# The last normalisation inside the layers' block, with scale and residual in one VectorE operation

## What was changed

`last_norm` is gone. Its work is appended to the program of each engine in `layers`, inside the same program block. The products go to the first 128 columns of the three large PSUM tiles, and each waits for its own block's `x_ready`. VectorE inverts the root and then multiplies by it and adds `x1` in one `scalar_tensor_tensor`; GpSimd has no part any more. The three stores stay one per block, now on SyncE's program of the same program block.

```diff
--- before.py
+++ after.py
@@ -81,8 +81,7 @@
         weights = Weights(nc, ctx, wqkv_in, scales_in, wo_in, w1_in, b1_in, w2_in, cols_in, window_in, rope_in)
         kept = Kept(nc, ctx)
         linear_attention(nc, x_in, wqv_in, lin_w_in, square_in, weights, kept, x1, x0T, xT, square, center_w, eps)
-        layers(nc, weights, kept, x0T, xT, ident, mean_w, center_w, eps)
-        last_norm(nc, x1, xT, center_w, eps, out)
+        layers(nc, weights, kept, x1, x0T, xT, ident, mean_w, center_w, eps, out)
 
 
 class Weights:
@@ -605,7 +604,7 @@
                     pool.memset(kept.vwin[:, :, NW // 2 + f, :, :, :], 0.0)
 
 
-def layers(nc, weights, kept, x0T, xT, ident, mean_w, center_w, eps):
+def layers(nc, weights, kept, x1, x0T, xT, ident, mean_w, center_w, eps, out):
 
     with ExitStack() as ctx:
         def sb(name, shape):
@@ -664,6 +663,9 @@
             "maxed max_taken summed inverted weighted residual1 hatted gated x_ready "
             "q_folded k_folded q_added q_scaled k_added k_scaled"
         ).split()
+        y = sb("y", [P, GRID, P])
+        norm = Norm(nc, ctx, "ln_last", eps[:, 0:1], GRID, 1)
+        turned, added, stored = sem("turned"), sem("added"), sem("stored")
         S = {name: sem(name) for name in names}
         S.update(tables_loaded=weights.tables_loaded)
         block = ctx.enter_context(nc.Block())
@@ -723,6 +725,10 @@
 
         def heads_of(half):
             return slice(half * HEADS // 2, (half + 1) * HEADS // 2)
+
+        def centred(k):
+
+            return (tiles[0][:, 0:P], tiles[1][:, 0:P], tiles[2][:, 0:P])[k].unsqueeze(1)
 
         def wait_free(pe, use, n):
 
@@ -772,6 +778,11 @@
                     sp.wait_ge(S["down_done"], n - HALO)
                     weights.load_w2(sp, layer + 1)
 
+            for k in range(GRID):
+                sp.wait_ge(added, k + 1)
+                sp.dma_start(out[k * P:(k + 1) * P, :], y[:, k, :]).then_inc(stored, 16)
+            sp.wait_ge(stored, 16 * GRID)
+
         @block.tensor
         def _(pe):
             def project(n, k, use, c):
@@ -963,6 +974,11 @@
                     turn_probs(m - 1, 1)
                     attend(m - 1, 0)
 
+            for k in range(GRID):
+                pe.wait_ge(S["x_ready"], BLOCKS - HALO - GRID + k + 1)
+                pe.matmul(centred(k)[:, 0, :], xT[:, LAYERS % 2, 1 + k * P:1 + (k + 1) * P], center_w[:, :],
+                          start=True, stop=True).then_inc(turned, 1)
+
         @block.scalar
         def _(act):
             def stage(n):
@@ -1145,6 +1161,11 @@
                     copy_probs(m - 1, 1)
                 if has(m):
                     copy_v(m, 0)
+
+            for k in range(GRID):
+                act.wait_ge(turned, k + 1)
+                norm.square(act, k, centred(k))
+                norm.root(act, k)
 
         @block.vector
         def _(dve):
@@ -1344,6 +1365,14 @@
                 if has(m):
                     polish(m)
 
+            for k in range(GRID):
+                rstd = norm.rstd[:, k:k + 1]
+                dve.wait_ge(norm.rooted, k + 1)
+                dve.reciprocal(rstd, norm.std[:, k:k + 1]).then_inc(norm.inverted, 1)
+                dve.wait_ge(norm.inverted, k + 1)
+                dve.scalar_tensor_tensor(out=y[:, k, :], in0=centred(k)[:, 0, :], scalar=rstd, in1=x1[:, HALO + k, :],
+                                         op0=ALU.mult, op1=ALU.add).then_inc(added, 1)
+
         @block.gpsimd
         def _(pool):
             def tables(n):
@@ -1394,52 +1423,6 @@
                 if has(m):
                     fold(m, 1, "k")
                     fold(m, 0, "q")
-
-
-def last_norm(nc, x1, xT, center_w, eps, out):
-
-    with ExitStack() as ctx:
-        y = ctx.enter_context(nc.sbuf_tensor("y", [P, GRID, P], F32))
-        ps = ctx.enter_context(nc.psum_tensor("ps_last", [P, GRID, 512], F32))
-        turned = ctx.enter_context(nc.semaphore("turned"))
-        added = ctx.enter_context(nc.semaphore("added"))
-        stored = ctx.enter_context(nc.semaphore("stored"))
-        norm = Norm(nc, ctx, "ln_last", eps[:, 0:1], GRID, 1)
-        block = ctx.enter_context(nc.Block())
-
-        def centred(n):
-            return ps[:, n:n + 1, 0:P]
-
-        @block.tensor
-        def _(pe):
-            for n in range(GRID):
-                pe.matmul(ps[:, n, 0:P], xT[:, LAYERS % 2, 1 + n * P:1 + (n + 1) * P], center_w[:, :],
-                          start=True, stop=True).then_inc(turned, 1)
-
-        @block.scalar
-        def _(act):
-            for i in range(GRID):
-                act.wait_ge(turned, i + 1)
-                norm.square(act, i, centred(i))
-                norm.root(act, i)
-
-        @block.vector
-        def _(dve):
-            for i in range(GRID):
-                norm.scale(dve, i, centred(i), y[:, i:i + 1, :])
-
-        @block.gpsimd
-        def _(pool):
-            for n in range(GRID):
-                pool.wait_ge(norm.done, n + 1)
-                pool.tensor_tensor(y[:, n, :], y[:, n, :], x1[:, HALO + n, :], ALU.add).then_inc(added, 1)
-
-        @block.sync
-        def _(sp):
-            for n in range(GRID):
-                sp.wait_ge(added, n + 1)
-                sp.dma_start(out[n * P:(n + 1) * P, :], y[:, n, :]).then_inc(stored, 16)
-            sp.wait_ge(stored, 16 * GRID)
 
 
 # ---- launch: the host lays the inputs out, in the types they come in ----
```

## What the kernel has to compute

```python
def _layernorm(x, axis=-1, eps=1e-05):
    m = jnp.mean(x, axis=axis, keepdims=True)
    v = jnp.var(x, axis=axis, keepdims=True)
    return (x - m) / jnp.sqrt(v + eps)
...
    x = x + _layernorm(_L0_attn_ref(_layernorm(x, axis=-1), L0_attn_Wq, L0_attn_Wv, L0_attn_q_norm_w, L0_attn_v_norm_w), axis=-1)
    x = x + _layernorm(_L0_ffn_ref(_layernorm(x, axis=-1), L0_ffn_Wqkv, L0_ffn_q_scale, L0_ffn_k_scale, L0_ffn_Wo, L0_ffn_ln_g, L0_ffn_ln_b, L0_ffn_W1, L0_ffn_b1, L0_ffn_W2, L0_ffn_b2), axis=-1)
    return x
```

## Where the time went without the edit

| what | before |
|---|---|
| time, median | 445.2 us |
| time, lowest | 445.14 us |
| the profiled execution's own time | 443.86 us |
| span of its slowest core (core 6) | 442.0 us |
| spans of the eight cores | 439.9 to 442.0 us |
| TensorE busy (matmul) | 387.3 us, 88% |
| VectorE, ScalarE, GpSimd busy | 73%, 69%, 65% |

### Profiler output for the unedited kernel

One profiled execution on the slowest core, in us unless ns is written; L12 is line 12 of the kernel. 1 busy time (PEld: TensorE's weight loads), 2 busy tenths in 40 slices (PEclk: granted clock), 3 DMA queues, 4 the chain that ended last, 5 costly groups with the idle time before them and its releaser, 6 DMA issues. The chain is left out here.

```text
span 442.0 us, 11462 instructions; the slowest of 8 cores (439.9 to 442.0 us)
## 1 busy us (share of the span) xinstructions
PE 387.3 (88%) x4118; PEld 275.0 (62%) x4118; DVE 320.8 (73%) x786; ACT 306.2 (69%) x686; POOL 289.4 (65%) x281
## 2 busy tenths in 40 slices
PE   1682759999999999999999999999999999998755
PEld 1341336677667767766776766676676777676644
DVE  4766578978678787868778786877878696785522
ACT  4426436578777787877778787777778787776743
POOL 9664498976586867657686765768686666866001
PEclk9986689999999999999999999999999999999995
DMA  5970040340635414462426344073541404133100
GB/s 161 285 254 1 1 96 18 80 97 2 147 113 125 108 38 93 148 144 62 85 49 190 83 111 96 6 174 96 125 105 28 98 3 95 26 74 72 26 1 18
DMA packets 94061, 39.06 MB, mean 88 GB/s; under 512 B 82104, under 2 KB 92086, under 8 KB 93238
## 3 DMA queue, kind: packets, MB, share of 16 engines
q1 hardware_dynamic: 93574, 37.82, 34.9%
q10 hardware_dynamic: 432, 0.52, 0.4%
HBM read 18.21 MB, written 0.20 MB: 42 GB/s over the span
## 5 line engine op out<-in xcount | busy, mean ns | idle before, releaser
L1371 POOL TENSOR_TENSOR squares<-squares 128x512 f32<-128x512 f32 x76 | 76.3, 1004 | 66.8 <-ACT squares L993 63.9
L784 PE MATMUL tile<-wqkv,xs 128*128 128x512 f32 x228 | 116.6, 612 | 2.8 <-ACT xs L976 1.7
L1378 POOL TENSOR_TENSOR rot<-rot,root 128x512 f32<-128x512 f32 x76 | 76.9, 1043 | 37.6 <-DVE root L1202 37.6
L1360 POOL TENSOR_TENSOR rot<-rot,rot_sin 128x512 f32<-128x512 f32 x76 | 94.5, 1277 | 0.0
L1156 DVE TENSOR_TENSOR rot<-tile,table 128x512 f32<-128x512 f32 x76 | 52.2, 687 | 40.8 <-ACT squares L993 38.3
L1168 DVE TENSOR_TENSOR rot_sin<-tile,table 128x256 f32<-128x256 f32 x152 | 56.6, 414 | 0.0
L784 PEld LDWEIGHTS tile<-wqkv,xs 128*128 128x128 f32 x228 | 37.6, 197 | 17.5 <-issue 13.2
L794 PE MATMUL tile<-square,rot 128*128 128x128 f32 x304 | 44.0, 279 | 4.6 <-POOL rot L1378 4.6
L993 ACT ACTIVATE squares<-tile 128x512 f32<-128x512 f32 x76 | 43.1, 593 | 6.9 <-PE tile L784 6.5
L794 PE MATMUL tile<-square,probs 128*128 128x128 f32 x304 | 44.1, 278 | 4.1 <-ACT probs L1012 0.7
L794 PEld LDWEIGHTS tile<-square,probs 128*128 128x128 f32 x304 | 33.4, 141 | 22.7 <-issue 15.9
(11 more groups left out here) (134 smaller groups left out, 679.5 us busy)
## 6 DMA issues: line engine op xcount, KB each, us to landing
vwin<-vtok SPq DMA_DIRECT2D x114, 128.0 KB, 3.0
wqkv<-in_wqkv SPq DMA_DIRECT2D x6, 1536.0 KB, 9.8
vwin<-vtok SPq DMA_DIRECT2D x76, 64.0 KB, 2.3
wo<-in_wo SPq DMA_DIRECT2D x6, 512.0 KB, 5.1
w<-in_w SPq DMA_DIRECT2D x6, 341.0 KB, 3.1
scales<-in_scales SPq DMA_DIRECT2D x1, 768.0 KB
w<-in_w SPq DMA_DIRECT2D x12, 64.0 KB
x<-in_x SPq DMA_DIRECT2D x4, 128.0 KB, 5.3
```

The costliest lines, as they stand in the source:

```text
L784: pe.matmul(dst[:, c * 512:(c + 1) * 512], xs1[:, n % 2, :], wqkv[:, layer % 2, k * INNER + c * 512:k * INNER + (c + 1) * 512], start=True ...
L1360: pool.tensor_tensor(r, r, rot_sin[:, k, heads_of(half), :, :].rearrange("p h a d -> p (h a d)"), ALU.add)\
L1371: pool.tensor_tensor(kept_part, kept_part, added_part, ALU.add).then_inc(S[f"{use}_folded"], 1)
L1378: pool.tensor_tensor(r, r, bcast(root[:, n % 2, heads], 2, DH), ALU.mult)\
```

## On the chip

About level: a run takes 0.4% less time than it did.

| what | before | after |
|---|---|---|
| time, median (6 runs each) | 445.0 us | 443.08 us |
| time, lowest | 443.96 us | 442.39 us |
| ratio, with its 95% interval | | 0.996 (0.9945 to 0.9975) |
| the profiled execution's own time | 443.86 us | 443.17 us |
| span of its slowest core | 442.0 us (core 6) | 441.4 us (core 3) |

The ratio makes 1.8 us less of 445 (1.1 to 2.4 us). That is faster beyond the uncertainty, and within 2%. One of the six runs of each kernel was a slow one (472.28 and 466.15 us), and the ratio goes by the other five.

The account below looks back on a forecast made before the run. The prediction took the last 6 us of 442 as one chain without overlap. An earlier start (0.7) plus the fused operation (0.45) gave 1.15 us less; with perhaps 0.1 us for a block's closing, 445.2 goes to 444.0 us, range 443.0 to 445.1.

Parts of the forecast that it names:

- step 2: Start of the tail: the first centring product and ScalarE's first square come about 0.7 us earlier.
- Only the last microseconds change: Last 6 us of 442: one chain from last down product to store, nothing overlapping; everything ahead of 435 us stays.
- The third product waits for the residual at no loss: Third centring product needs the last residual at 436.01; the first two hold TensorE until about 436.7, so no loss.
- The fused operation saves 0.45 us: End of the chain: last reciprocal to end of add takes 0.55 us instead of 1.0, saving 0.45 us.
- ScalarE's table is in place already: Tail's squares on ScalarE: its table is already loaded, so it takes the first square earlier and keeps its pace.
- a second table load or a shifted stream: Merged program: ScalarE reloads its table (some 1.3 us) or earlier steps shift by a microsecond; time 445.6 us.
- The 0.1 us for the closing of a program block: End of one program block: an unseen closing of perhaps 0.1 us on either side of the sum.

## Afterwards

### Why the prediction was right, and which of its terms was too small

The main cause of the measured outcome (443.08 us against 445.0, ratio 0.996, 95% interval 0.9945 to 0.9975) is a shorter tail: from the start of the last down product to the end of the last sum 6.27 us before, 4.73 us after, 1.54 us less. Three parts make it up, each shown by a run:

- 0.83 us, since two of the three centring products no longer wait for the last residual. With the merged kernel made to wait for it with all three, the first square came at +3.12 us instead of +2.29 (counted from the start of the last down product), and the kernel took 444.03 us. Of these, some 0.45 us are the distance in that run from the end of the down product (+1.84) to the start of the first centring product (+2.29), and the rest, 0.37 us, is the restart of TensorE (step 2 below).
- 0.24 us, since no program block ends ahead of the products: in that same run the first square came at +3.12 us instead of +3.36, and the product started 0.06 us after the residual's end instead of 0.33 us.
- 0.47 us, since the last add is part of VectorE's operation. With the add given back to GpSimd and all else as after, the last sum ended at +5.21 instead of +4.74, and the kernel took 443.68 us; with this part alone the last sum ended at +5.80 instead of +6.27, and the kernel took 444.11 us against 444.85.

The prediction, step by step:

1. Only the last microseconds change, and they are one chain in which nothing overlaps. Right in what it was used for (the first two blocks' scales and adds do run beside ScalarE's next squares, and only the third is exposed): the last down product starts at 432.9 us before and 433.0 us after on the mean of the eight cores, and what follows the last sum is 1.9 to 2.0 us in both.
2. The first centring product starts 0.7 us earlier, and the first square follows by as much. The mechanism was right and the size too small: the square came 1.07 us earlier. The 0.7 us were the distance from the old start of the product to the end of the down product, and the new product was thought to need as long as the old one from its start to the square, 0.81 us. But that old product started on an idle TensorE, and its weight load stood in the open. After the change TensorE never stops: the weights are loaded from 0.42 us before the down product's end, and the square comes 0.46 us after that end (436.47 to 436.93). In the run where all three products waited for the residual, start to square was 0.83 us again. The missing 0.37 us are the restart of TensorE; how much of them is the weight load and how much the start of the product itself, no run separates.
3. The third product waits for the residual at no loss. Right: ScalarE takes its three squares in steps of 0.60 and 0.58 us before and after alike.
4. The fused operation saves 0.45 us. Measured 0.47 us (the rows it was read from give 1.02 less 0.55), with its own duration at 0.35 us as taken from the same operation elsewhere in the profile.
5. ScalarE's table is in place already; a second table load or a shifted stream could eat the gain. Neither came: the last table load starts 0.62 us after the down product's start and takes 1.28 us, before and after. But it was close to setting the pace. On the slowest core it ends 0.39 us ahead of the first square. On the one core whose clock was up (core 6 of the kernel after) the square follows it at once, with no wait for TensorE:

```profile
433.97 1.28 ACT L1082 ACT_TABLE_LOAD   x1
...
435.26 0.28 ACT L184 ACTIVATE ln_last_sq<-tile 128x128 f32<-128x128 f32 x1
```

The sum was 1.15 us with a time of 444.0 us and a range of 443.0 to 445.1; the tail gave 1.54 us, the median was 443.08 us, just above the lower bound. Three of the six runs lie below it (442.39, 442.76 and 442.99 us), so that the median lies inside is in part luck. The 0.1 us for the closing of a program block rests on no row: the crossing was already in the 0.7 us, and measured 0.24 us. And 0.2 us of the distance to 444.0 are not the change: the kernel before took 445.0 us this time, where the sum starts from 445.2. What lies between the 1.54 us of the tail and the 1.8 us of the ratio is within its interval (1.1 to 2.4 us). The run with the fused operation alone also fell by more than its tail (0.9 us against 0.47), again within the interval, and no mean start of the last down product in the profiles is earlier than the 432.9 us of before (433.0 to 433.5 us). The spans of all eight cores, over the same executions as the ratios, say more. Their mean is 441.24 us before, 440.73 with the fused operation alone (0.51 less, where the tail gave 0.47), 440.26 merged with GpSimd adding (0.98, tail 1.06), 440.46 merged with all products behind the last residual (0.78, tail 0.71) and 439.79 after (1.45, tail 1.54; five executions, taken apart from the others). Each of these means is known to about 0.1 us, so nothing is left that would have to be gained ahead of the tail. The time goes by the slowest core, and there the mean fell by more, from 442.94 to 441.14 us: the slowest core stood 1.70 us above the mean of the eight before and 1.35 us after. Why it stands closer is open.

The restart fits what the Trainium skill says in "TensorE: Matmul & The Clock Gate", section "Architectural detail: the array is 16× 32×32, not 1× 128×128": TensorE's queue can pull a weight load ahead of products in flight. The trace agrees: the centring weights start to load 0.42 us before the down product ends. The Trainium skill, "Perfetto Trace Analysis", section "Tensor Engine Instruction (MATMUL, LD_WEIGHTS)", adds that a product's end in the trace is an estimate. The parts above are counted between starts, and by ScalarE's first square in place of the product's end. The 0.42, 0.45 and 0.46 us lean on the end of the down product, which the start of VectorE's residual, 0.04 us behind it, bears out.

### What to carry to other kernels

When a tail is moved into the block of the work ahead of it, don't shift its old timeline to the new start: an operation that used to restart an idle engine loses that restart too (0.37 of 1.07 us here, at the lower clock), so count to the first consumer, and look what else that consumer has to finish first: here a table load, 0.39 us short of being the limit. Of several blocks' tails only what the last block can't hide counts, here one hand-over with its add (0.47 us of a chain of three). And a program block's end waits for every engine, so that work put ahead of it is only free while it is not the last to finish.

### What the runs showed of the hardware that was not expected

TensorE's granted clock falls just ahead of the tail, on the slowest core of every kernel here. The kernel before, slowest core, busy time by stretches (columns: stretch, its length, busy us and instructions of PE, PEld, DVE, ACT, POOL, then the granted clock, DMA share and GB/s):

```profile
423.00:426.00 3.00, 2.02 (x16) 1.86 (x16) 0.29 (x1) 0.51 (x2) 0.00 (x0) 1.00 0.00 0
426.00:429.00 3.00, 0.87 (x4) 0.59 (x4) 0.34 (x3) 1.70 (x7) 0.00 (x0) 1.00 0.00 0
429.00:432.00 3.00, 1.71 (x7) 1.52 (x8) 0.58 (x3) 1.54 (x2) 0.00 (x0) 0.64 0.00 0
432.00:435.00 3.00, 3.00 (x13) 2.44 (x13) 1.05 (x3) 1.69 (x4) 0.00 (x0) 0.50 0.00 0
435.00:438.00 3.00, 2.25 (x8) 1.69 (x8) 0.48 (x2) 1.51 (x6) 0.00 (x0) 0.50 0.00 0
```

TensorE is busy for 0.87 us of the three from 426, and then the granted clock goes to 0.50 (1.2 of 2.4 GHz) for the rest. On two of the eight cores before it was back at its upper level during the last products: there the three centring products took 0.91 us instead of 1.62, and the tail to the last sum 5.66 to 5.71 us instead of 6.27. After the change, the one core that had it back (core 6) took 4.36 us instead of 4.74. The faster clock gives 0.38 us there instead of 0.6, since the first square could not start sooner: ScalarE's table load ended at +1.90 and the square began at +1.91.

The end of a program block costs 0.30 to 0.33 us from the last engine's end to the first instruction of the next, whichever engine was last: VectorE before the change, TensorE where two products were put ahead. The hand-over from VectorE to TensorE inside a program block takes 0.06 us.
